# Every instruction of a four-block attention kernel given a fixed place in its engine's order

### What does this kernel compute?

```python
# L0: pre-norm block: self-attention, cross-attention, gated feed-forward
x = attention(ln(x), ln(x), ...) + x
x = attention(ln(x), context, ...) + x
x = geglu_ff(ln(x), ...) + x                 # 128 -> 2*512 -> 128
# L1: post-norm block: self, cross, relu feed-forward
x = ln(x + mha(x, x)); x = ln(x + mha(x, context)); x = ln(x + relu(x @ w1 + b1) @ w2 + b2)
# L2: one cross-attention
x = ln(x + mha(x, context))
# L3: pre-norm block; q, k, v and the softmax are rounded to 8-bit steps
x = attn_q(ln(x), ln(x)) + x
x = attn_q(ln(x), context) + x
x = a * gelu(g) @ ff_w2 + ff_b2 + x          # a, g = split(ln(x) @ ff_w1 + ff_b1)
```

### Which lines change?

The greedy choice and its table `LEAD` are gone. A table `ORDER` gives every step a place, and `schedule` takes the steps in the order of these places; durations, bank choice and filler rule stay. As two steps may now stand in an order that the greedy choice never gave, a few dependencies that the old order alone had kept are written into the plan, and the instructions get waits of their own: the copies, scales and gates that reuse the buffer of an earlier attention's output wait for its projection, the feed-forward's addition waits for the attention's addition, and the first products of the quantised attentions wait for their operands at every step rather than at the first one. No arithmetic changes.

```diff
-CHOICE = 0.05
-LEAD = {('load', 2): -46.5, ('load', 3): -49.0, ('load', 5): 122.6, ('load', 6): -69.5, ('load', 7): 4.3,
...
+ORDER = {
+    "load": (124, 0, 476, 141, 46, 62, 170, 378, 970),
...
+    "weight_mean": (448, 337, 458, 349, 246, 336, 449, 561),
...
+    "store": (1468, 1487)}
...
+        n = self.added[kind] = self.added.get(kind, -1) + 1
+        if kind in ORDER:
+            self.steps[-1].place = ORDER[kind][n]
...
-                acts[c] = gate_before[f] = add("scalar", "gate", f, s, c, after=[gates[c], acts[c - 1]])
+                acts[c] = gate_before[f] = add("scalar", "gate", f, s, c, after=[gates[c], acts[c - 1], adds[s].read])
...
-        return ("x_add", (f, s)), add("vector", "ff_add", f, s, after=[x])
+        return ("x_add", (f, s)), add("vector", "ff_add", f, s, after=[x, adds[s]])
...
+        read = adds[s].read if a in AFTER_KEPT else None
         if not direct(g):
-            x = add("scalar", "out_copy", a, s, g, after=[x])
+            x = add("scalar", "out_copy", a, s, g, after=[x, read])
...
-    for _ in p.steps:
-        best = None
-        last = p.of_engine["scalar"][-1:]
-        for e, todo in released.items():
-            if e == "scalar" and last and last[0].kind == "gate" and last[0].args[-1] < 3:
-                todo = [x for x in todo if x.kind == "gate" and x.args[:2] == last[0].args[:2]]
-            times = [(earliest(x), x) for x in todo]
-            times = [(t, x) for t, x in times if t is not None]
-            if times:
-                soon = min(t for t, _ in times) + CHOICE
-                t, x = max(((t, x) for t, x in times if t <= soon), key=lambda c: (c[1].weight + lead(c[1]), -c[0]))
-                if best is None or t < best[0]:
-                    best = t, x
-        t, x = best
+    for x in sorted(p.steps, key=lambda x: x.place):
+        t = earliest(x)
...
-                        pe.wait_ge(*at("q_masked", (a, 0, j + PAIR - 1)))
-                        if u == 0 and n == 0:
-                            for s in range(STREAMS):
-                                pe.wait_ge(*at("k_int", (a, s)))
+                        for e in range(PAIR):
+                            pe.wait_ge(*at("q_masked", (a, 0, j + e)))
+                        for s in range(STREAMS):
+                            pe.wait_ge(*at("k_int", (a, s)))
...
+                        if a in AFTER_KEPT:
+                            act.wait_ge(*at("projected", (AFTER_KEPT[a], s)))
...
+                        act.wait_ge(*at("projected", (LAST_KEPT[f], s)))
```

More of the change, by code:

```diff
@@ L97 @@
 KEPT = ("L0s", "L0c", "L3s", "L3c",)
+AFTER_KEPT = {"L0c": "L0s", "L3c": "L3s"}
+LAST_KEPT = {"L0": "L0c", "L3": "L3c"}
 FOLDED = {"L0c": "L0n2", "L1c": "L1n1", "L2c": "L1n3"}
@@ L163, in __init__ @@
         self.done = None
-        self.weight = self.before = self.behind = 0.0
+        self.place = 0
+        self.before = self.behind = 0.0
 TAKES = {
@@ L185 @@
 TABLE_LOAD = 1.3
-CHOICE = 0.05
-LEAD = {('load', 2): -46.5, ('load', 3): -49.0, ('load', 5): 122.6, ('load', 6): -69.5, ('load', 7): 4.3,
-        ('load', 8): 310.9, ('load', 9): -41.6, ('load', 10): 20.3, ('identity',): 10.2, ('center_vectors',): -230.7,
-        ('vectors_centred',): -48.1, ('weight_mean', 'L1s'): -424.7, ('weight_centred', 'L1s'): -38.6,
[120 rows of a table removed]
-        ('store', 0, ('x_add', ('L3', 0))): 50.3, ('center', 'L3n2', 1): -71.3, ('project_n', 'L3s', 1): -208.2,
[10 rows of a table removed]
-        ('ff_add', 'L3', 1): 37.3, ('store', 1, ('x_add', ('L3', 1))): 23.2}
+ORDER = {
+    "load": (124, 0, 476, 141, 46, 62, 170, 378, 970),
+    "identity": (45,),
+    "center_vectors": (21,),
+    "vectors_centred": (26,),
+    "weight_mean": (448, 337, 458, 349, 246, 336, 449, 561),
+    "weight_centred": (770, 594, 781, 583, 292, 459, 949, 1063),
+    "fold_bias": (47, 48, 53, 57, 52, 58),
+    "fold_weight": (320, 428, 989),
+    "center": (1, 3, 289, 444, 385, 479, 803, 932, 965, 1077, 1110, 898, 1003, 1029, 1107, 1126, 1277, 1412, 1364, 1445),
+    "square": (2, 5, 302, 462, 402, 505, 809, 941, 979, 1092, 1115, 908, 1007, 1041, 1118, 1133, 1279, 1415, 1370, 1447),
+    "variance": (4, 6, 325, 467, 403, 506, 837, 946, 984, 1101, 1119, 909, 1011, 1042, 1120, 1134, 1303, 1416, 1371, 1455),
+    "rstd": (7, 9, 340, 468, 405, 507, 847, 947, 985, 1108, 1121, 910, 1012, 1050, 1124, 1135, 1305, 1420, 1372, 1456),
+    "normalise": (8, 12, 473, 509, 906, 948, 1045, 1109, 1122, 969, 1013, 1097, 1125, 1137, 1306, 1426, 1381, 1462),
+    "to_q": (24, 22, 321, 409, 545, 556, 838, 990, 1123, 916, 1044, 1327, 1382),
+    "to_k": (10, 17, 531, 551, 1131, 1138),
+    "part_hi": (29, 11, 23, 19, 546, 536, 557, 553),
+    "part_rest": (30, 13, 28, 20, 552, 537, 565, 554),
+    "part_mid": (40, 14, 33, 31, 555, 538, 566, 560),
+    "part_lo": (44, 18, 36, 32, 558, 549, 568, 567),
+    "spread": (25, 77, 91, 92, 37, 42, 70, 81, 559, 573, 597, 606, 575, 586, 589, 611),
+    "spread_k": (34, 35, 93, 94, 41, 59, 71, 73, 564, 562, 602, 598, 578, 584, 590, 599),
+    "spread_q": (78, 85, 96, 97, 55, 63, 89, 90, 576, 585, 608, 607, 588, 587, 643, 612),
+    "to_v": (15, 27, 572, 569, 1136, 1142),
+    "values": (16, 39, 574, 571, 1140, 1143),
+    "context_k": (65, 66, 67, 69, 60, 64, 492),
+    "context_v": (49, 50, 38, 43, 51, 54, 548, 563),
+    "context_integers": (547,),
+    "mask_k": (623,),
+    "context_blocks": (68, 754, 577),
+    "clear_values": (570,),
+    "score": (82, 87, 99, 103, 112, 117, 130, 133, 140, 154, 162, 167, 174, 182, 193, 195, 56, 61, 75, 79, 206, 220, 227, 235,
+        245, 260, 267, 272, 281, 295, 309, 316, 579, 581, 591, 593, 600, 604, 613, 616, 626, 633, 644, 652, 658, 671, 673, 683,
+        692, 706, 711, 719, 727, 738, 742, 751, 763, 776, 783, 790, 797, 812, 820, 828),
+    "row_max": (83, 88, 100, 104, 113, 119, 136, 137, 149, 155, 163, 168, 175, 188, 196, 197, 72, 74, 76, 80, 207, 234, 236,
+        237, 252, 261, 269, 273, 294, 306, 310, 324, 580, 582, 592, 595, 601, 605, 614, 617, 627, 635, 645, 653, 659, 681, 682,
+        684, 693, 713, 714, 721, 728, 749, 750, 752, 768, 788, 789, 795, 810, 823, 831, 832),
+    "max_hi": (105, 142, 169, 198, 84, 243, 284, 326, 596, 618, 654, 688, 722, 753, 796, 833),
+    "max_mid": (114, 143, 179, 199, 86, 248, 285, 330, 603, 619, 655, 689, 723, 767, 806, 839),
+    "turn_max": (125, 150, 190, 218, 95, 256, 288, 331, 609, 637, 665, 700, 733, 772, 807, 840),
+    "q_max": (126, 151, 192, 221, 98, 257, 303, 339, 610, 638, 666, 709, 737, 779, 816, 841),
+    "score_t": (131, 134, 139, 144, 148, 152, 158, 160, 165, 171, 176, 178, 184, 186, 191, 194, 202, 205, 209, 214, 215, 219,
[5 rows of a table added]
+    "exp": (132, 135, 145, 146, 156, 157, 159, 161, 166, 172, 177, 183, 185, 187, 200, 201, 203, 208, 210, 216, 217, 222, 224,
[5 rows of a table added]
+    "times_v": (147, 153, 173, 180, 181, 189, 204, 211, 225, 230, 240, 250, 251, 263, 270, 276, 121, 127, 138, 164, 278, 287,
[3 rows of a table added]
+    "out_copy": (212, 327, 420, 452, 695, 842, 921, 1052, 958, 1096),
+    "out_sums": (213, 277, 328, 384, 427, 437, 455, 471, 704, 762, 853, 891, 922, 928, 1055, 1066, 960, 995, 1103, 1106),
+    "out_reciprocals": (242, 290, 387, 395, 430, 445, 472, 478, 755, 771, 892, 903, 923, 933, 1056, 1072, 992, 996, 1111, 1114),
+    "out_scale": (244, 300, 388, 396, 451, 446, 489, 482, 802, 805, 893, 904, 935, 934, 1081, 1073, 1002, 1001, 1112, 1116),
+    "project_n": (298, 301, 460, 461, 389, 397, 490, 491, 804, 808, 936, 940, 967, 968, 976, 977, 1082, 1085, 899, 905, 1004,
+        1005, 1035, 1036, 1037, 1038, 1113, 1117, 1278, 1414, 1369, 1446),
+    "centred_copy": (315, 404, 819, 988, 912, 1043),
+    "project": (318, 329, 474, 475, 398, 407, 503, 510, 1280, 1428, 1377, 1452),
+    "x_add": (338, 477, 408, 511, 1281, 1466, 1417, 1453),
+    "x_q": (348, 410, 854, 991, 917, 1053),
+    "x_score": (350, 363, 368, 353, 415, 417, 421, 429, 855, 861, 870, 873, 999, 997, 1016, 1008, 924, 929, 937, 953, 1054,
+        1058, 1067, 1069),
+    "x_max": (351, 364, 372, 354, 416, 424, 432, 441, 856, 871, 872, 874, 1006, 998, 1021, 1009, 926, 930, 938, 954, 1057,
+        1059, 1068, 1074),
+    "x_exp": (370, 376, 393, 390, 422, 425, 436, 443, 869, 879, 897, 900, 1010, 1000, 1034, 1027, 931, 939, 971, 972, 1070,
+        1071, 1086, 1088),
+    "turn_x": (377, 382, 383, 392, 394, 400, 411, 412, 431, 434, 438, 440, 453, 456, 463, 465, 883, 885, 890, 895, 901, 902,
+        914, 918, 1014, 1015, 1019, 1025, 1039, 1040, 1051, 1061, 942, 944, 950, 951, 973, 980, 982, 986, 1075, 1076, 1079,
+        1083, 1089, 1091, 1098, 1099),
+    "x_moved": (381, 386, 391, 399, 401, 406, 413, 414, 886, 888, 894, 896, 911, 913, 915, 919),
+    "gate": (480, 484, 487, 493, 481, 485, 488, 494, 517, 520, 521, 524, 518, 522, 523, 525, 1429, 1427, 1431, 1437, 1430,
+        1435, 1436, 1438, 1464, 1469, 1463, 1465, 1471, 1473, 1474, 1477),
+    "gated": (483, 486, 496, 499, 519, 527, 529, 534),
```

(84 more changed lines are left out.)

### What does the profiler show before the change?

One profiled execution on the slowest core, in us unless ns is written; L12 is line 12 of the kernel. 1 busy time (PEld: TensorE's weight loads), 2 busy tenths in 40 slices (PEclk: granted clock), 3 DMA queues, 4 the chain that ended last, 5 costly groups with the idle time before them and its releaser, 6 DMA issues.

```text
span 324.7 us, 7753 instructions; the slowest of 8 cores (323.4 to 324.7 us)
## 1 busy us (share of the span) xinstructions
PE 304.4 (94%) x2736; PEld 198.5 (61%) x2736; DVE 256.4 (79%) x527; ACT 236.0 (73%) x510; POOL 69.3 (21%) x116
## 2 busy tenths in 40 slices
PE   8899999999999998999999999999998899988986
PEld 7765333455677776544344666676677675756776
DVE  2789999988877687999987895574739788998763
ACT  3786687688378778478799548676771689998685
POOL 9190002230003000000000000000000457666240
PEclk9999999999999999999999999999999899999999
DMA  5980000000000000000000000000000000000000
GB/s 124 243 284 11 3 2 0 2 2 0 2 2 3 0 2 2 0 2 3 3 0 2 2 0 2 1 2 0 2 1 0 2 2 1 2 2 1 3 2 16
DMA packets 3252, 5.95 MB, mean 18 GB/s; under 512 B 784, under 2 KB 1936, under 8 KB 3216
## 3 DMA queue, kind: packets, MB, share of 16 engines
q1 hardware_dynamic: 3216, 5.46, 6.0%
HBM read 5.33 MB, written 0.13 MB: 17 GB/s over the span
## 4 chain that ended last, share of the span: by engine, by line
PE 52%; DVE 37%; issue 6%; ACT 4%; POOL 0%; DVEq 0%; POOLq 0%
DVE neg_max L1803 18%; PE banks L1265 7%; PE banks L1384 6%; PE banks L1176 5%; PE banks L1273 5%; PE banks L1252 4%; PE banks L1305 4%; PE banks L1409 3%; PE banks L1368 2%; DVE L0s_terms L1817 2%; PE banks L1199 2%; PE banks L1208 2%; PE banks L1218 2%; DVE neg_max L1900 2%; PE banks L1346 2%
## 5 line engine op out<-in xcount | busy, mean ns | idle before, releaser
L1545 ACT ACTIVATE probs<-banks 128x512 f32<-128x512 f32 x128 | 69.7, 594 | 21.8 <-PE banks L1368 20.7
L1803 DVE TENSOR_REDUCE neg_max<-banks 128x2 f32<-128x1024 f32 x64 | 74.9, 1216 | 4.3 <-PE banks L1332 4.3
L1176 PE MATMUL banks<-mean_weights 128*128 128x128 f32 x314 | 50.1, 294 | 1.9 <-POOL complement L1078 1.2
L1176 PEld LDWEIGHTS banks<-mean_weights 128*128 128x128 f32 x314 | 42.7, 200 | 10.1 <-issue 6.6
L1129 POOL TENSOR_TENSOR hidden<-hidden,out_sums 128x256 f32<-128x256 f32 x10 | 7.3, 728 | 156.6 <-ACT out_sums L1558 156.6
L1384 PE MATMUL banks<-probs,v_ones 128*32 128x256 f32 x512 | 39.4, 390 | 0.0
L1586 ACT ACTIVATE probs<-banks,neg_max_scaled,quant_scalars 128x512 f32<-128x512 f32 x32 | 24.6, 777 | 7.5 <-POOL neg_max_scaled L1144 7.4
L1265 PE MATMUL banks<-identity,cross_scores 128*77 128x128 f32 x144 | 25.3, 279 | 0.2
L1151 POOL TENSOR_SCALAR probs<-probs,prob_reciprocals 128x512 f32<-128x512 f32 x32 | 21.9, 696 | 8.3 <-DVE prob_reciprocals L1908 8.0
L1707 DVE TENSOR_REDUCE neg_max<-banks 128x8 f32<-128x616 f32 x24 | 19.0, 792 | 3.7 <-PE banks L1252 3.6
L1265 PEld LDWEIGHTS banks<-identity,cross_scores 128*77 128x77 f32 x144 | 17.8, 147 | 6.5 <-issue 2.1
(11 more groups left out here) (178 smaller groups left out, 628.0 us busy)
## 6 DMA issues: line engine op xcount, KB each, us to landing
weights<-weights_in SPq DMA_DIRECT2D x3, 512.0 KB, 13.2
weights<-weights_in SPq DMA_DIRECT2D x3, 256.0 KB, 10.0
weights<-weights_in SPq DMA_DIRECT2D x1, 704.0 KB, 8.6
weights<-weights_in SPq DMA_DIRECT2D x1, 448.0 KB, 11.3
weights<-weights_in SPq DMA_DIRECT2D x2, 192.0 KB, 8.7
term_rows<-term_rows_in SPq DMA_DIRECT2D x4, 96.0 KB, 4.4
weights<-weights_in SPq DMA_DIRECT2D x1, 320.0 KB, 13.4
x<-x_t SPq DMA_DIRECT2D x2, 128.0 KB, 2.6
```

The source lines that it names most:

```text
L1176: nc.tensor.matmul(banks[:, place, 0:128], mean_w[:, :], mean_w[:, :], start=True, stop=True)
L1545: nc.scalar.activation(P[:, p.place["probs", (a, s, g, kt)], SEQ * e:SEQ * e + SEQ], bank(("score_t", args)), ACT.Exp, scale=SCALE[a]).the ...
L1803: nc.vector.tensor_reduce(nmax[:, ATTENTIONS.index(a), s, u, h:h + PAIR], banks[:, place:place + PAIR, :], AX.X, ALU.max, negate=True).the ...
```

### How fast was the old version?

| | |
|---|---|
| median of 3 runs | 326.56 us |
| profiled execution: span of the slowest core | 324.7 us |
| spans of the eight cores | 323.4 to 324.7 us |
| TensorE matmul busy | 304.4 us (94%), of it 50.1 us the constant filler products |
| VectorE busy | 256.4 us (79%) |
| ScalarE busy | 236.0 us (73%) |
| GpSimd busy | 69.3 us (21%) |
| granted TensorE clock, mean of a core | 0.995 to 1.000 |
| chain that ended last | TensorE 52%, VectorE 37%, issue 6%, ScalarE 4% |

### What was predicted before the run?

The prediction took the kernel as bound by turns, with VectorE full in some stretches and dependent chains setting the pace in 32.3 us elsewhere. One eighth of that gave 326.56 - 4.0 = 322.5 us, range 317.5 to 328 us.

### Did it help?

Faster: a run takes 1.1% less time than it did.

The new order takes 323.82 us (median of 20 runs) against 326.48 us before, 2.7 us less. The ratio is 0.9894, 95% interval 0.9871 to 0.9918, which is 1.1% or about 3.5 us. The ratio leaves out four of the new kernel's 20 runs, one in which a whole die was slowed and three that took over 1.5% more than its fastest, while the spans and clocks pooled over runs further down leave out only the first kind. In those three (325.5, 326.42 and 326.67 us) single cores ran at a low clock, which belongs to this kernel, as will be seen, so 2.7 us is the fairer figure. Its times scatter: most lie between 320.6 and 326.7 us, those of the kernel before mostly between 325.7 and 327.4 us. The profiled execution took 324.96 us, its slowest core spans 323.2 us.

A forecast was written before the change was run, and what follows sets the result against it.

The forecast's parts named there:

- An eighth of the 32.3 us without useful work, 4.0 us.: 100 to 140, 240 to 260 and 300 us to the end: closer interleaving wins one eighth of 32.3 us, 4.0 us.
- latencies that no order removes: Within the 32.3 us: most is latency of dependent chains ending in one place, which reordering cannot remove.
- Nothing from the stretches that VectorE fills.: 20 to 60 and 140 to 160 us: VectorE's row maxima fill them; no gain taken, at most 0.7 us available.
- The way to the other side: Stretches VectorE fills: four stops of one row maximum each, about 1.2 us, give about 331 us; chance of slower 0.15.
- The added waits: Waits the change adds across the kernel: most long met when reached, so nothing added to the time.

### Why the number was right and the sum was not

The forecast was 322.5 us, 4.0 us less than before; measured were 323.8 us and a gain of 2.7 us by the medians (3.5 us by the ratio). That it came out near is luck: two misses of opposite sign cancelled.

**The main cause.** The new order is worth 7.9 us on a core whose clock stays full: over all runs such cores (mean clock 0.999 or 1.000; 177 of 240 readings before, 23 of 152 now) span 323.7 us with the old order and 315.8 us with the new one. The device waits for the slowest of eight cores, though. With the old order that one took 324.5 us, 0.8 us more than a core at full clock; with the new one 321.9 us, 6.1 us more. In the old order none of 240 readings of a core's mean clock was under 0.99; in the new one 86 of 152 were. Over those 152 a straight line gives span = 315.3 + 231 x (1 - clock) us, with a correlation of 0.96. Gain 7.9 us, given back 6.1 - 0.8 = 5.3 us, left 2.6 us in the medians of the slowest core. So a third of the order's worth reached the device, because in each of the 19 runs pooled at least one core's mean clock was 0.989 or lower.

**"An eighth of the 32.3 us without useful work, 4.0 us."** This term took an eighth of the time in which TensorE was idle or ran fillers, in three stretches: 100 to 140 us, 240 to 260 us and the last 25 us. It was half its size and stood in the wrong places. At full clock the 22 us between the third block's last scores and the fourth block's attention became 0.3 us longer and the last 29 us 0.7 us longer: there the reading that these are latencies that no order removes was right, and an eighth of them should not have been taken. The stretch from the first block's first cross-attention maximum to the second block's first row maximum went from 52.5 to 53.4 us, but the clearing told of below hides a gain there: on the one core of the profiled execution that it missed, the stretch took 51.6 us. Most of the gain came from places that the forecast did not count: 2.2 us ahead of the first block's first row maximum (20.3 us before, 18.1 us now, on the two cores compared; some 1.5 us in the medians of all eight), 1.2 us in the second block's self-attention, 2.6 us in the two cross-attentions after it, and 4.0 us in the quantised self-attention, where two or three engines alternate and VectorE's idle time fell from 4.4 to 2.5 us. Split on the chip, the old order up to the second block with the new one behind it gave 317.8 us at full clock (5.9 us gained), the reverse 321.8 us (1.9 us): together 7.8 of the 7.9 us.

**"Nothing from the stretches that VectorE fills."** This held, within a microsecond or two. From the first to the last row maximum the first block went from 46.2 to 45.4 us and the second from 42.3 us (124.7 to 167.0 us) to 43.9 us (122.5 to 166.4 us); the 1.2 us that the second block's self-attention gained lie behind its row maxima.

**The clock was missing from the sum.** The forecast counted fillers only as time without useful work, though the row that it read for 240 to 260 us has a granted clock of 0.94. The fillers keep the clock at its upper level, 2.4 GHz, more often, and the change took out a quarter of them (157 to 117 products) with no line of the diff on them, as the plan puts them where its model expects TensorE to wait. With the new order the falls to 1.2 GHz (0.50 of full) come between 28 and 44 us, around 100 us, behind 250 us and in the last 45 us. In the profiled execution of the old order there was, ahead of the span's end, only a short one on three of eight cores, around 257 to 261 us. Two runs show the cause from both sides: with 24 more fillers in the new order 30 of 32 readings were at 0.995 or more, and the two of four runs in which no core was under 0.99 took 319.83 and 320.61 us; the old order with 49 fillers fewer and nothing else changed was 1.2% slower (ratio 1.0117), with 14 of 24 readings under 0.99, though none of the falls in its profiled execution came before 256 us. By the Trainium skill (TensorE: Matmul & The Clock Gate, What's actually happening) "the default state is throttled, and activity releases the throttle", with two states. The traces agree on the two states, 0.50 and 1.00, and that fewer fillers mean more falls. But the recorded busy share does not tell when the clock falls or comes back: on one core it stayed at 0.51 through 10 us in which TensorE was recorded busy throughout, and that core's neighbour, at the same place of the same program, kept 1.00.

**The way to the other side** was a step placed ahead of one that is ready sooner, in four stops of 1.2 us. One stop of that size did appear, of another kind. The plan has a duration for every step and none for a collision: GpSimd's clearing of a 128x2048 tile stood beside VectorE's scaling of the first block's last norm, which took 2.57 us in place of the 0.81 us of the kernel before, with TensorE idle 2.14 us behind it. With only the clearing moved to the start of GpSimd's order, the scaling took 0.82 us, cores at full clock took 313.5 us in place of 315.8 us, and the device 320.66 us (median of four; ratio 0.9787, 0.9671 to 0.9902). The Trainium skill (SBUF — State Buffer, SBUF: two separate sides) says that GpSimd and VectorE share a pair of ports under an exclusive lock: of a GpSimd instruction and a VectorE instruction in a mode that uses two ports, whichever comes second waits for the whole of the other. Which mode the scaling ran in is not in the trace, but its times agree, and show the wait over two instructions in a row: the scaling started at 97.18 us, just behind a GpSimd multiplication (97.13 to 97.86 us), and ended at 99.75 us, after the clearing (97.80 to 99.61 us).

**The added waits** were put at nothing. The two kernels' traces don't contradict that, but no run had them alone, so it stays open. Open too is why one core's clock falls at 30 us and another's does not, when in the 4 us before TensorE was busy 3.47 us on both.

### What carries over to other kernels?

When a kernel's filler products are placed by a plan, a better plan removes them as a side effect: count them before and after, stage by stage, and look at the clock and span of every core, not only at the slowest one's busy shares. On eight cores a rare fall on one is paid by all, so compare the cores at full clock for what an order is worth and the slowest for what is paid. And give the planner the pairs of steps that must not run side by side on VectorE and GpSimd, since a list of durations does not hold them: here an in-place float32 scaling and a clearing.

### What did the runs show of the hardware that was not expected?

- The granted clock of one core halves while cores with the same program keep theirs, for some 3 us up to most of 20 us (0.58 mean from 252 to 272 us), with TensorE's record busy for 19.25 of these 20 us: a high busy share does not show that the clock will come back.
- GpSimd held VectorE's in-place float32 scaling of a 128x256 tile up as long as it ran: 0.41 us alone, 0.82 us beside a multiplication of 0.73 us, 2.57 us beside the multiplication and a clearing of 1.81 us. On one core of eight the scaling went ahead of the same clearing, took 0.82 us, and the clearing took 1.95 us. The record does not show what decides between the two.
- In the old order 49 fillers of about 0.3 us each (50.1 us for 157) cost little: cores without a fall took 323.7 us with them and 323.05 us (two readings only) without.
